# An eight-core decoder: where GpSimd's last angle steps, the weight splits and one output bank stand

### What does this kernel compute?

```python
def reference(x, ctx_1024, fside_BxSx4_0, ...):     # x: (32, 128, 128) float32
    x = _layernorm(x + L0_attn(x))                   # "rope": 16 heads of 8, rotary, softmax
    x = _layernorm(x + L0_xattn(x, ctx, ctx))        # "cross0": 16 heads of 64, softmax
    x = _layernorm(x + L0_ffn(x))                    # "experts0": 8 experts, top 1, gelu
    x = _layernorm(x + L1_attn(x))                   # "levels": hierarchical attention
    x = _layernorm(x + L1_xattn(x, ctx, ctx, boxes)) # "cross1": softmax(log(clip(g)) + a)
    x = _layernorm(x + L1_ffn(x))                    # "experts1": 8 experts, top 2, relu
    return x

def box_relational_embedding(boxes):                 # "geometry": feeds g of cross1
    pos = jnp.stack([delta_x, delta_y, delta_w, delta_h], axis=-1)   # logs of distances, sizes
    mul = (100.0 * pos)[..., None] * dim_mat
    return jnp.concatenate([jnp.sin(mul), jnp.cos(mul)], axis=-1)
```

### What does the change do?

It has three parts. The last of the two steps of each angle becomes a part of its own, placed at g = 2 of the same row, behind the rope norm's small steps of that quarter. The splits of the experts' weights 1 to 3 of layer 0 go one row later each, on ScalarE and GpSimd alike. The last second product of experts layer 0 goes to bank 1 in place of bank 7 and leaves out the wait for the sum before it; bank 1 is then free for levels once the last sum is made, and levels claims it behind `scores(1, 0)`.

```diff
--- before.py
+++ after.py
@@ -35,7 +35,7 @@
 
 
 DISTANCE_AT, FLOOR_AT, LOG_AT = ((0, 1), (0, 3)), ((0, 3), (1, 1)), (3, 1)
-DIFFERENCE_AT, ANGLE_AT = ((3, 2), (3, 3)), (((3, 3), (4, 0)), ((4, 2), (5, 0)))
+DIFFERENCE_AT, ANGLE_AT = ((3, 2), (3, 3)), (((3, 3), (4, 0), (4, 2)), ((4, 2), (5, 0), (5, 2)))
 BOUND_AT, SINE_AT, COSINE_AT = ((5, 0), (6, 0)), (7, 3), (8, 0)
 
 
@@ -46,10 +46,10 @@
     (("rope", 0), ("geometry", 0)),
     (("rope", 1), ("geometry", 1)),
     (("rope", 2), ("geometry", 2), ("split0", 0)),
-    (("rope", 3), ("cross0", -1), ("geometry", 3), ("split0", 1)),
-    (("rope", 4), ("cross0", 0), ("geometry", 4), ("split0", 2)),
-    (("rope", 5), ("cross0", 1), ("geometry", 5), ("split0", 3)),
-    (("rope", 6), ("cross0", 2), ("geometry", 6)),
+    (("rope", 3), ("cross0", -1), ("geometry", 3)),
+    (("rope", 4), ("cross0", 0), ("geometry", 4), ("split0", 1)),
+    (("rope", 5), ("cross0", 1), ("geometry", 5), ("split0", 2)),
+    (("rope", 6), ("cross0", 2), ("geometry", 6), ("split0", 3)),
     (("cross0", 3), ("experts0", -1), ("geometry", 7)),
     (("cross0", 4), ("geometry", 8), ("experts0", 0)),
     (("cross0", 5), ("experts0", 1), ("values0", 0)),
@@ -315,12 +315,12 @@
                 pool.wait_ge(self.s_ang, n + 2)
                 scaled(m, m, 1.0, -MAGIC).then_inc(self.s_ang, 1)
             else:
-                for step, turn in enumerate((TWO_PI_HI, TWO_PI_LO)):
-                    pool.wait_ge(self.s_ang, n + 3 + 2 * step)
-                    scaled(off, m, -turn, 0.0).then_inc(self.s_ang, 1)
-                    pool.wait_ge(self.s_ang, n + 4 + 2 * step)
-                    in_pieces(self.W, lambda a, z: pool.tensor_tensor(t[:, a:z], t[:, a:z], off[:, a:z], ALU.add))\
-                        .then_inc(self.s_ang, 1)
+                step, turn = part - 1, (TWO_PI_HI, TWO_PI_LO)[part - 1]
+                pool.wait_ge(self.s_ang, n + 3 + 2 * step)
+                scaled(off, m, -turn, 0.0).then_inc(self.s_ang, 1)
+                pool.wait_ge(self.s_ang, n + 4 + 2 * step)
+                in_pieces(self.W, lambda a, z: pool.tensor_tensor(t[:, a:z], t[:, a:z], off[:, a:z], ALU.add))\
+                    .then_inc(self.s_ang, 1)
 
         def quarter(k, g):
             if (k, g) == (-1, 0):
@@ -328,7 +328,7 @@
             for q in range(self.PB):
                 if (k, g) == DISTANCE_AT[q]:
                     distance(q)
-                for part in range(2):
+                for part in range(3):
                     if (k, g) == ANGLE_AT[q][part]:
                         angle(q, part)
         return quarter
@@ -2031,7 +2031,7 @@
         bank_h, at_y = core.bank[0:2], (3, 5) if top2 else (7,)
         STEPS = E * HALVES
         before = core.take_banks(2 + 3 * layer, bank0=(self.s_a, FC * STEPS * (layer + 1)),
-                                 bank1=(self.s_a, FC * STEPS * (layer + 1)),
+                                 bank1=(self.s_a, FC * STEPS * 2) if top2 else (self.s_acc, STEPS),
                                  **{f"bank{n}": (self.s_acc, STEPS * (layer + 1)) for n in at_y})
 
         def step_of(k, g):
@@ -2049,8 +2049,13 @@
         def hidden_chunk(c):
             return bank_h[c // 2][:, (c % 2) * TB:(c % 2 + 1) * TB]
 
+        def apart(i):
+
+            return not top2 and i == STEPS - 1
+
         def y_half(i):
-            return core.bank[at_y[i % len(at_y)]][:, (i % 2) * TB:(i % 2 + 1) * TB]
+            bank = bank_h[1] if apart(i) else core.bank[at_y[i % len(at_y)]]
+            return bank[:, (i % 2) * TB:(i % 2 + 1) * TB]
 
         def tensor(pe):
             def hidden(tile, e, i):
@@ -2074,7 +2079,7 @@
                 e = i % E
                 pe.wait_ge(self.s_a, FC * (i + 1))
 
-                if i >= len(at_y):
+                if i >= len(at_y) and not apart(i):
                     pe.wait_ge(self.s_acc, i + 1 - len(at_y))
                 for t in range(HB):
                     for c in range(FC):
@@ -2557,9 +2562,10 @@
                     scores(k + 1, 0)
             else:
                 if k == 0:
-                    claim(pe, before, 0, 1)
+                    claim(pe, before, 0)
                     weigh_values(0, 0)
                     scores(1, 0)
+                    claim(pe, before, 1)
                     weigh_values(0, 1)
                 if more:
                     project(k + 1, 5)
```

### What did one profiled run look like?

One profiled execution on the slowest core, in us unless ns is written; L12 is line 12 of the kernel. 1 busy time (PEld: TensorE's weight loads), 2 busy tenths in 40 slices (PEclk: granted clock), 3 DMA queues, 4 the chain that ended last, 5 costly groups with the idle time before them and its releaser, 6 DMA issues.

```text
span 423.8 us, 9440 instructions; the slowest of 8 cores (407.9 to 423.8 us)
## 1 busy us (share of the span) xinstructions
PE 380.1 (90%) x3659; PEld 334.8 (79%) x3659; DVE 244.6 (58%) x655; ACT 216.0 (51%) x487; POOL 171.7 (41%) x305
## 2 busy tenths in 40 slices
PE   6788967989989999899899999979899988999994
PEld 3344654879779999899889998968778777999994
DVE  3898685487752222833859798734656566323523
ACT  1377873354449447465705262634555644634641
POOL 3902189992005124681232834502512222623370
PEclk9999999599987888888888888878999998999998
DMA  7800110018105773000045121000220000000000
GB/s 218 265 7 2 49 52 0 2 34 214 53 2 198 201 168 111 2 0 4 2 109 143 37 68 53 0 2 0 51 50 4 0 2 2 0 2 2 15 0 14
DMA packets 20797, 22.64 MB, mean 53 GB/s; under 512 B 3216, under 2 KB 15760, under 8 KB 20752
## 3 DMA queue, kind: packets, MB, share of 16 engines
q1 hardware_dynamic: 20752, 22.03, 18.1%
HBM read 19.66 MB, written 2.36 MB: 52 GB/s over the span
## 4 chain that ended last, share of the span: by engine, by line
PE 68%; DVE 13%; ACT 6%; issue 5%; POOL 5%; DMA 1%; SPq 0%; POOLq 0%; DVEq 0%; ACTq 0%
PE bank L2081 14%; PE bank L1518 4%; PE bank L2452 4%; PE bank L2471 4%; PE bank L2068 4%; PE bank L1563 3%; PE bank L2069 3%; PE bank L2070 3%; PE bank L1036 3%; PE bank L966 2%; PE bank L1597 2%; PE bank L2491 2%; PE bank L1587 2%; PE bank L1542 2%; DVE rope_top L713 2%
## 5 line engine op out<-in xcount | busy, mean ns | idle before, releaser
L2081 PE MATMUL bank<-experts_w,experts_hidden 128*128 128x128 f32 x512 | 68.0, 291 | 2.0 <-DVE experts_acc L2211 2.0
L2081 PEld LDWEIGHTS bank<-experts_w,experts_hidden 128*128 128x128 f32 x512 | 65.3, 207 | 2.3 <-ACT experts_hidden L2130 1.4
L2130 ACT ACTIVATE experts_hidden<-bank,experts_b 128x256 f32<-128x256 f32 x128 | 51.0, 476 | 30.6 <-PE bank L2070 30.5
L2211 DVE SCALAR_TENSOR_TENSOR experts_acc<-bank,experts_gates,experts_acc 128x128 f32<-128x128 f32 x56 | 17.1, 347 | 72.3 <-PE bank L2081 72.2
L2068 PE MATMUL bank<-experts_x_high,experts_w_high 128*128 128x256 f32 x128 | 39.9, 311 | 0.5 <-ACT experts_hidden L2130 0.4
L1491 POOL TENSOR_TENSOR probs_mem<-probs_mem,cross_inv 128x512 f32<-128x512 f32 x16 | 16.6, 1039 | 56.0 <-DVE cross_inv L1728 56.0
L2069 PE MATMUL bank<-experts_x_low,experts_w_high 128*128 128x256 f32 x128 | 37.2, 290 | 0.0
L2070 PE MATMUL bank<-experts_x_high,experts_w_low 128*128 128x256 f32 x128 | 37.1, 290 | 0.0
L2068 PEld LDWEIGHTS bank<-experts_x_high,experts_w_high 128*128 128x128 f32 x128 | 26.0, 203 | 1.1 <-issue 0.9
L2280 POOL TENSOR_TENSOR experts_acc<-experts_gates,experts_b 128x256 f32<-128x256 f32 x32 | 20.0, 626 | 15.2 <-DVE experts_gates L2189 11.2
L2069 PEld LDWEIGHTS bank<-experts_x_low,experts_w_high 128*128 128x128 f32 x128 | 26.0, 203 | 0.1
(11 more groups left out here) (273 smaller groups left out, 928.2 us busy)
## 6 DMA issues: line engine op xcount, KB each, us to landing
experts_w<-in_f_w SPq DMA_DIRECT2D x8, 512.0 KB, 5.0
experts_w<-in_f_w SPq DMA_DIRECT2D x16, 256.0 KB, 5.1
box_features<-lev_mem SPq DMA_DIRECT2D x2, 1024.0 KB, 4.5
cross_feats<-box_features SPq DMA_DIRECT2D x16, 128.0 KB, 4.0
att_wq<-in_x_wq SPq DMA_DIRECT2D x2, 512.0 KB, 7.5
att_wk<-in_x_wk SPq DMA_DIRECT2D x2, 512.0 KB, 8.3
att_wo<-in_x_wo SPq DMA_DIRECT2D x2, 512.0 KB, 9.7
experts_b<-in_f_b SPq DMA_DIRECT2D x2, 512.0 KB, 7.2
```

The source lines that it names most:

```text
L2081: mm = pe.matmul(y_half(i)[:, t * D:(t + 1) * D], self.hid[:, i % 2, c, t * S:(t + 1) * S], self.w2[:, e, c, :], start=(c == 0), stop=(c = ...
L2130: act.activation(self.hid[:, i % 2, c, :], hidden_chunk(c), func, bias=self.b1[:, layer, e, c:c + 1]).then_inc(self.s_a, 1)
```

### How long did it take before?

| | |
|---|---|
| time, median of 3 runs | 433.11 us (428.03 to 447.13) |
| the profiled execution | 425.59 us; span of its slowest core (core 2) 423.8 us |
| spans of the eight cores | 414.9, 408.1, 423.8, 421.8, 422.4, 422.6, 414.7, 407.9 us |
| granted TensorE clock of the eight | 0.943, 0.964, 0.899, 0.897, 0.890, 0.904, 0.939, 0.960 |
| busy on core 2 | TensorE 90%, VectorE 58%, ScalarE 51%, GpSimd 41% |
| shares of the chain of waits | TensorE 68%, VectorE 13%, ScalarE 6%, GpSimd 5% |
| clock of core 2 by stretch | 64 to 75 us 0.89; 75 to 84 us 0.56; 84 to 121 us 1.00; 121 to 131 us 0.66; 131 to 225 us 0.82 |
| clock from 75 to 84 us on the others | 1.00 on cores 0 and 6, 0.57 to 0.63 on cores 1, 3, 4, 5, 7 |
| clock from 131 to 225 us on the others | 0.96 to 1.00 on cores 0, 1, 6, 7; 0.81 to 0.82 on cores 3, 4, 5 |

### What happened to the run time?

The kernel now needs 3.9% less time.

The first comparison gave 420.53 us (408.34 to 423.74, 10 runs) against 428.3 us (425.01 to 447.13, 10 runs), and a ratio of 0.961 (95% interval 0.951 to 0.971): faster. A second comparison gave 418.75 us (7 runs) against 420.53 us (11 runs), and a ratio of 0.977 (0.971 to 0.983). Both ratios are taken over the runs that count as undisturbed, and they differ because in the first comparison such runs of the kernel before had cores at a mean clock of about 0.90 (four in the profiled one; the others, all of 425 us or more, by their times) and those of the changed kernel had none, while in the second neither kernel had any. So the second is the like-for-like one. Its interval holds 0.98, so it shows a gain, but does not settle that the gain is over 2%.

A forecast was written before the change was run, and what follows sets the result against it. GpSimd's list was taken to hold TensorE up at the third rope norm. Gains of 3.9 + 1.5 + 0.7 = 6.1 us, less 1 us for splits, leave 5 us off some 431 us: 426 us, range 419 to 433 us.

The forecast's parts named there:

- the term for the norms: Rope phase, third norm on GpSimd: moving angle work and a split behind it gains TensorE's whole idle time of 3.88 us.
- The third norm: GpSimd's small steps of the third rope norm, starting at 73.20 us, can start some 8.7 us earlier.
- The low clock from 75 to 84 us: TensorE after its idle time, clock 0.56: about 4 us more at full clock, of which 1.5 us is counted.
- The splits: Splits moved into later rows, where TensorE waits for ScalarE too, may take back 1 us.
- The last product of the first experts layer in bank 1: End of experts layer 0: the product no longer waits for the sum of 0.62 us, gaining 0.7 us with small gaps.
- The throttle: TensorE, fuller from 65 us, throttled in the experts: 3% more over 94 us and what follows, ending near 437 us.

### Why was the prediction wrong in size?

The forecast was 426 us, 5 us less than some 431 us; over ten runs the kernel before took 428.3 us. Measured at an equal clock the change gained more: the median of the executions without a core under 0.93 fell from 418.2 us (10) to 408.3 us (5), by 9.9 us, a ratio of 0.977 (0.971 to 0.983). The measured median of 420.53 us lay in the range of 419 to 433 us, near its low end; the gain was near twice the one forecast. The direction and the place of the gain were right.

**Main cause of the outcome.** The small steps of the third and fourth norms of the rope phase, which ScalarE's normalise and TensorE's transposes of x wait for, stood in GpSimd's list behind geometry's angle work. The change puts one angle step of 4.3 us and one split of 2.8 us behind them, and the fourth norm's steps start at 85.84 us in place of 92.72 us. From the first to the fourth transpose of x TensorE took 51.7 us before; after, 44.7 us on ten of 16 cores and 45.8 to 46.1 us on six. With the angle steps moved alone it took 47.4 to 48.5 us, with the splits moved alone 48.7 to 48.9 us, with both and the last product left in bank 7 44.7 us on seven of eight cores. The whole span follows: its mean over the cores at a clock of 0.93 or more was 412.1 us before, 409.3 us with either move alone, 405.0 us with both, and 402.8 us with the bank part added. The Trainium skill says in "PSUM — Partial Sum Buffer", section "Engine vs sequencer instructions", that GpSimd's queue is strictly first in, first out. The trace agrees: the norm's step starts at 92.72 us, when the angle step of 89.98 us and 2.78 us ends.

**The step that failed** was the term for the norms: it took the third norm's idle time of 3.88 us, added 1.5 us for the low clock after it and took off 1 us for the splits, 4.4 us in all, where 7.0 us was measured on most cores. The forecast priced only the wait that could be seen as idle time, and stopped at the third norm. The fourth stood behind two angle steps and a split too, on a list that GpSimd worked through without a pause from 55 to 93 us, so it moved by the sum of what was taken out ahead of it. Its wait was hidden on the core that was read: there TensorE was slowed by its clock until the x was nearly ready. On another core of the same execution, with a clock of 1.00 there, the same delay showed as 4.10 us of idle time.

**The third norm** was said to be able to start 8.7 us earlier, with 1.65 us of idle time ahead of the split counted as saved. It started 6.98 us earlier: without the split the angle work still waits 1.59 us, for VectorE. This slip did not touch the sum, which took only the 3.88 us.

**The low clock from 75 to 84 us** was said to be worth 1.5 us. In the kernel before it cost nothing: cores at 0.56 and at 1.00 there reached the fourth transpose 51.7 us after the first alike, and with the splits moved alone a clock of 0.66 stayed from 70 to 80 us while 2.9 us was gained. The forecast was right that another engine sets the pace there, but named VectorE and ScalarE where it was GpSimd's list, and counted a part regardless. With GpSimd's list shortened the clock does count, at an earlier place: the six cores of the changed kernel with a clock of 0.96 from the first to the fourth transpose took 1.1 to 1.4 us longer than the ten with 1.00, and on each of them GpSimd idled 1.20 to 1.53 us for VectorE ahead of the third norm.

**The splits** were said to take back 1 us in later rows. No loss was seen: the stretch from the fourth transpose to the first expert product took 36.3 us on average after and 37.6 us before, at a level clock. This 1.3 us goes with the clock (on every core traced, 35.5 us at 0.95, 36.7 to 36.9 us at about 0.91, 37.9 to 38.3 us at about 0.87). The splits are instead 2.9 us of the gain.

**The last product of the first experts layer in bank 1** was priced at 0.7 us and gave 1.0 us: the wait of 0.79 us and 0.2 us from two runs of products that became one. The later claim of the bank cost nothing, as forecast. In the total time this part does not stand clear of the spread: the ratio is 0.977 with it and 0.978 without, and the mean spans differ by 1.0 us where it is alone and by 2.2 us on top of the other parts.

**The throttle**, named as the way to end slower, did not eat the gain: cores at a mean clock of 0.93 or more had a median span of 412.4 us before and 402.1 us after, and those under it 424.6 us and 417.1 us. At most a little of it was seen: a core of the changed kernel at 0.80 from 131 to 225 us took 86.8 us from the first expert product to the first value product of levels, against 84.8 us on core 2 of the kernel before at 0.82. The price named for it was also too high by its own working: 3% from 131 us to the end of the span of 423.8 us is 8.8 us, and leads from 426 us to 435 us, not to 437 us. But the clock explains why the first comparison showed 0.961. Core 2 of the profiled execution of the kernel before ran at 0.82 from 131 to 225 us, and took those 84.8 us where core 1 of the same execution took 75.9 us. That is 8.9 us which the changed kernel's profiled execution happened not to pay, and which the change does not save: the kernel before ran without a core under 0.93 in 10 of 23 executions and the changed one in 5 of 19. Why all ten runs of the kernel before in the first comparison took 425 us or more is not shown.

**Left open.** Stretches at a level clock account for 8.8 us in the profiled executions, the mean spans of all such cores for 9.3 us, the medians of whole executions for 9.9 us. The stretch from the first levels value product through cross1 to the second experts layer takes 137.7 to 147.8 us on cores at a level clock, with and without the change. It is long mostly where the granted clock over it is low (138.0 us at 0.96 and 144.9 us at 0.91 on cores 7 and 6 of one execution; over the 52 such cores of all traced executions its length and the time lost to the clock, its length times one less the granted clock, correlate at 0.88). Which of the two brings the other is not shown.

### What carries over to other kernels?

When an engine with a long queue of background work also does tiny steps that others wait for, price a reordering at each such step in turn, by all that is taken out ahead of it, and not by the idle time that the waiting engine shows at the first. Measure the distance between the same two instructions on all cores: where cores with different clocks arrive together, the clock is not what sets the point. Measure it again after the change: with the list shortened, the cores with the lower clock arrived 1.1 to 1.4 us later. Before a ratio is believed, lay the granted clocks of the cores in the compared executions side by side.

### What did the hardware show beyond expectation?

The lower clock in the experts comes in pairs of cores. Over the 65 executions of this study's kernels with clocks on record, cores 0 and 1, 2 and 3, 4 and 5, or 6 and 7 had a mean clock under 0.93 together 67 times, and never one of a pair alone. On a die with such a pair the other pair stayed above 0.93 in 47 cases and was under it in 10. In one execution of the changed kernel core 0 had 0.80 from 131 to 225 us and core 3, of the same die, 1.00. Such a clock lies between the two levels of 1.2 and 2.4 GHz, and it is steady: core 2 of the kernel before shows 0.81 from 160 to 170 us, from 180 to 190 us and from 200 to 210 us, which is 0.81 x 2.4 = 1.94 GHz.

The Trainium skill, "TensorE: Matmul & The Clock Gate", section "Seeing it yourself", tells of a limiter that takes a whole die to 13/16 of the clock, 0.81. The level agrees with the 0.80 to 0.82 here; the reach does not, since in 47 of 57 cases it was one pair of cores, and the other pair of the die could stay at 0.99 or 1.00.
